# A graph network in one launch: parameter columns turned by TensorE, a second long-row load of the edge list, and a later start of the packing

## The edit

Three things change, all in the first part of the GCN sum. The eight head vectors of each of `a_src` and `a_dst` (two layers) came in sixteen transfers of 64 values down the partitions, behind a wait for the cleared buffer; now four transfers bring them as rows of 128 into a corner of the `hot` ring, TensorE turns them, and VectorE copies them into place. `mark` compares each entry of `dst` with the next one; the next entries were the same buffer moved by one, with two small transfers for the entry behind each partition's last; now the list, moved by one entry, is loaded into a second buffer (`c_now`) as long rows, and `mark` does its comparisons in another order. The 45 steps begin at group 18 instead of 3.

```diff
--- before.py
+++ after.py
@@ -1161,7 +1161,7 @@
             B["weight"] = [G["ps_rel"], G["ps_as"]]
             own = turn_ps[:, 0:S.NW * HEADS].rearrange("p (w h) -> p w h", h=HEADS)
         N = window_norm(T, K, S, L, layer, FEAT if gat else HID, gat, turn_ps)
-        ready = prepare(T) if prepare else None
+        ready = prepare(T, B["hot"]) if prepare else None
         Q = squeeze(T) if squeeze else None
 
         def between(name, eng, idx_staged):
@@ -1281,6 +1281,7 @@
 
     def clear(dve):
         dve.memset(a_now[:, :], -1)
+        dve.memset(c_now[:, :], -1)
         dve.memset(b_now[:, :], 0).then_inc(cleared, 1)
 
     def load(sp):
@@ -1288,10 +1289,8 @@
         rows = P - 1
         sp.dma_start(a_now[0:rows, 0:LP], dst[0:rows * LP].rearrange("(p e) -> p e", p=rows)).then_inc(listed, 16)
         sp.dma_start(a_now[rows:P, 0:rest], dst[rows * LP:E].rearrange("(a e) -> a e", a=1)).then_inc(listed, 16)
-        with M.nc.allow_non_contiguous_dma(reason="the entry after each partition's last"):
-            nexts = dst[LP:rows * LP].rearrange("(p e) -> p e", e=LP)
-            sp.dma_start(a_now[0:rows - 1, LP:LP + 1], nexts[:, 0:1]).then_inc(listed, 16)
-        sp.dma_start(a_now[rows - 1:rows, LP:LP + 1], dst[rows * LP:rows * LP + 1].rearrange("(a e) -> a e", a=1)
+        sp.dma_start(c_now[0:rows, 0:LP], dst[1:rows * LP + 1].rearrange("(p e) -> p e", p=rows)).then_inc(listed, 16)
+        sp.dma_start(c_now[rows:P, 0:rest - 1], dst[rows * LP + 1:E].rearrange("(a e) -> a e", a=1)
                      ).then_inc(listed, 16)
         sp.dma_start(b_now[0:rows, 0:LP], src[0:rows * LP].rearrange("(p e) -> p e", p=rows)).then_inc(listed, 16)
         sp.dma_start(b_now[rows:P, 0:rest], src[rows * LP:E].rearrange("(a e) -> a e", a=1)).then_inc(listed, 16)
@@ -1299,20 +1298,19 @@
     def mark(dve, link):
 
         d, s, c, e = [v[:, 0:LP] for v in (a_now, b_now, c_now, d_now)]
-        after = a_now[:, 1:LP + 1]
         dve.wait_ge(listed, 96)
         dve.tensor_copy(first_d[:, :], a_now[:, 0:1])
-        dve.tensor_tensor(e, s, d, ALU.is_equal)
-        yield
-        link(dve.tensor_tensor(c, after, d, ALU.not_equal))
+        link(dve.tensor_tensor(e, c, d, ALU.is_lt))
+        yield
+        link(dve.tensor_reduce(cols[:, 1:2], e, AX, ALU.add))
+        yield
+        link(dve.tensor_tensor(c, c, d, ALU.not_equal))
+        yield
+        link(dve.tensor_tensor(e, s, d, ALU.is_equal))
         yield
         link(dve.tensor_tensor(e, e, c, ALU.mult))
         yield
-        dve.tensor_reduce(cols[:, 0:1], e, AX, ALU.add)
-        yield
-        link(dve.tensor_tensor(c, after, d, ALU.is_lt))
-        yield
-        link(dve.tensor_reduce(cols[:, 1:2], c, AX, ALU.add))
+        link(dve.tensor_reduce(cols[:, 0:1], e, AX, ALU.add))
         yield
         link(dve.scalar_tensor_tensor(out=c, in0=d, scalar=0.0, in1=e, op0=ALU.is_ge, op1=ALU.subtract))
         yield
@@ -1519,7 +1517,7 @@
     def dve_program(dve, idx_staged):
         link = Chain(dve, step)
         past = [(NG + 1, 1, void_dve(dve, link))] if NG2 < NG else []
-        return ([(3, 45, squeeze_dve(dve, link)), (84, 9, leads(dve, link)), (base + 10, 1, judge(dve, link))] +
+        return ([(18, 45, squeeze_dve(dve, link)), (84, 9, leads(dve, link)), (base + 10, 1, judge(dve, link))] +
                 [(at, 6, block_dve(dve, link, t, idx_staged)) for t, at in enumerate(starts)] + past)
 
     def landed(sp):
@@ -1752,10 +1750,10 @@
                 finish_dve=finish_dve, finish_act=finish_act)
 
 
-def prepare_weights(T, M, K, S, gats):
-
-    names = "loaded cleared turned taken headed placed".split()
-    loaded, cleared, turned, taken, headed, placed = [M.sem("prep_" + n) for n in names]
+def prepare_weights(T, M, K, S, gats, room):
+
+    names = "loaded cleared columns spaced turned taken headed placed".split()
+    loaded, cleared, columns, spaced, turned, taken, headed, placed = [M.sem("prep_" + n) for n in names]
     jobs = []
     for n, (W, a_src, a_dst) in enumerate(gats):
         F = W.shape[0]
@@ -1763,18 +1761,15 @@
         jobs.append((n, W, a_src, a_dst, F, KP, F // KP, T.sb(f"prep_wt{n}", [P, 2, F]),
                      T.sb(f"prep_heads{n}", [P, 2, 2 * HEADS])))
 
+    pairs = room[0:2, 0, :, :].rearrange("j (n q) p -> j n q p", q=2)
+
     def sp_program(sp):
+        for n, W, a_src, a_dst, F, KP, KF, wt, heads in jobs:
+            for q, a in enumerate((a_src, a_dst)):
+                sp.dma_start(pairs[:, n, q, :], a.rearrange("(j i) f -> j (i f)", i=2)).then_inc(loaded, 16)
         sp.wait_ge(cleared, 1)
-        with M.nc.allow_non_contiguous_dma(reason="a head's 64 values down the partitions"):
-            for n, W, a_src, a_dst, F, KP, KF, wt, heads in jobs:
-                sp.dma_start(K["w_in"][n][0:KF, :, 0:FEAT], W.rearrange("(k p) f -> p k f", p=KF)
-                             ).then_inc(loaded, 16)
-                for h in range(HEADS):
-                    rows = slice(HID * (h % 2), HID * (h % 2) + HID)
-                    for q, a in enumerate((a_src, a_dst)):
-                        col = q * HEADS + h
-                        sp.dma_start(heads[rows, h // 2, col:col + 1],
-                                     a[h:h + 1, :].rearrange("a f -> f a")).then_inc(loaded, 16)
+        for n, W, a_src, a_dst, F, KP, KF, wt, heads in jobs:
+            sp.dma_start(K["w_in"][n][0:KF, :, 0:FEAT], W.rearrange("(k p) f -> p k f", p=KF)).then_inc(loaded, 16)
 
     def dve_program(dve, ps):
         for n, W, a_src, a_dst, F, KP, KF, wt, heads in jobs:
@@ -1782,6 +1777,16 @@
                 dve.memset(K["w_in"][n][KF:P, :, :], 0.0)
             ins = dve.memset(heads[:, :, :], 0.0)
         ins.then_inc(cleared, 1)
+        dve.wait_ge(cleared, 1)
+        dve.wait_ge(columns, 1)
+        for n, W, a_src, a_dst, F, KP, KF, wt, heads in jobs:
+            at = 2 * P + 4 * n
+            for j in range(2):
+                for i in range(2):
+                    rows = slice(HID * i, HID * i + HID)
+                    to = heads[rows, j, :].rearrange("p (q h) -> p q h", q=2)[:, :, 2 * j + i]
+                    ins = dve.tensor_copy(to, ps[0][rows, at:at + 4].rearrange("p (q j) -> p q j", q=2)[:, :, j])
+        ins.then_inc(spaced, 1)
         m = q = 0
         for n, W, a_src, a_dst, F, KP, KF, wt, heads in jobs:
             for j in range(2):
@@ -1796,7 +1801,13 @@
                                 ).then_inc(placed, 1)
 
     def pe_program(pe, ps):
-        pe.wait_ge(loaded, 16 * (1 + 2 * HEADS) * len(jobs))
+        pe.wait_ge(loaded, 16 * 3 * len(jobs))
+        for n in range(len(jobs)):
+            for q in range(2):
+                at = 2 * P + 4 * n + 2 * q
+                mm = pe.transpose(ps[0][:, at:at + 2], pairs[:, n, q, :], K["ident"][0:2, 0:2])
+        mm.then_inc(columns, 1)
+        pe.wait_ge(spaced, 1)
         m = q = 0
         for n, W, a_src, a_dst, F, KP, KF, wt, heads in jobs:
             for j in range(2):
@@ -1951,7 +1962,7 @@
         dst_now = nc.dram_tensor("dst_now", (S.NG2 * GE,), I32).ap()
         mod_now = nc.dram_tensor("mod_now", (S.NG2, GE), BF16).ap()
         build_edges(nc, "gcn_", T, K, S, src, table0, mod_rows, HID, False, K["spread_ok"], 0, S.NG,
-                    lambda U: prepare_weights(U, T, K, S, [g[0:3] for g in gats]),
+                    lambda U, room: prepare_weights(U, T, K, S, [g[0:3] for g in gats], room),
                     lambda U: take_loops_out(U, T, K, S, src, dst, src_now, dst_now, mod_now))
         for n, (W, a_src, a_dst, bias, gamma, beta) in enumerate(gats):
             L = f"gat{n}_"
```

## What the kernel has to compute

```python
def _gcn_conv(x, src, dst, W, b, n):
    deg = jax.ops.segment_sum(jnp.ones_like(dst, jnp.float32), dst, n)
    dinv = jax.lax.rsqrt(jnp.maximum(deg, 1.0))
    norm = dinv[src] * dinv[dst]
    h = x @ W
    out = jax.ops.segment_sum(h[src] * norm[:, None], dst, n)
    return out + b

def _gat_conv(x, src, dst, W, a_src, a_dst, b, n):
    h = (x @ W).reshape(n, H, HID)                 # H = 4, HID = 64
    alpha_s = jnp.einsum('nhc,hc->nh', h, a_src)   # a_src, a_dst: (4, 64)
    alpha_d = jnp.einsum('nhc,hc->nh', h, a_dst)
    e = alpha_s[src] + alpha_d[dst]
    e = jnp.where(e > 0, e, NEG_SLOPE * e)
    emax = jax.ops.segment_max(e, dst, n)
    w = jnp.exp(e - emax[dst])
    wsum = jax.ops.segment_sum(w, dst, n)
    att = w / wsum[dst]
    out = jax.ops.segment_sum(att[:, :, None] * h[src], dst, n)
    return out.reshape(n, H * HID) + b
...
h = jax.nn.relu(_gcn_conv(x, src, dst, W_gcn, b_gcn, n))
h = _batch_norm(h, g0, beta0)
h = _gat_conv(h, src, dst, W1, a_src1, a_dst1, b1, n)
```

## Baseline

| | |
|---|---|
| time, median of 3 runs | 7819.01 us (7817.83 to 7819.31) |
| the profiled execution's own time | 7814.09 us |
| span of its profile | 7812.3 us |
| TensorE / VectorE / ScalarE / GpSimd busy | 59% / 61% / 20% / 63% of the span |
| granted TensorE clock, mean | 0.873 |
| `gcn_rows` gathers on GpSimd (L809) | 1614, 967 ns each |
| first GCN group on VectorE | 357.4 us |
| VectorE waits for `out_flat`'s loads, until | 421.8 us |

### Profiler output for the unedited kernel

One profiled execution on the slowest core, in us unless ns is written; L12 is line 12 of the kernel. 1 busy time (PEld: TensorE's weight loads), 2 busy tenths in 40 slices (PEclk: granted clock), 3 DMA queues, 4 the chain that ended last, 5 costly groups with the idle time before them and its releaser, 6 DMA issues. The chain is left out here.

```text
span 7812.3 us, 158820 instructions
## 1 busy us (share of the span) xinstructions
PE 4617.4 (59%) x24533; PEld 3706.4 (47%) x24534; DVE 4737.8 (61%) x12100; ACT 1597.3 (20%) x6879; POOL 4909.0 (63%) x5135
## 2 busy tenths in 40 slices
PE   4423444444444666666666656666666665799993
PEld 3323333333334444444444444444444443589993
DVE  8643222222223777777777777777777787764445
ACT  4400000000002111111111141111111112553331
POOL 0167777777774777777777727777777775025552
PEclk9999999999999787778777777877778787799997
DMA  6401111111113555555555535555555554412226
GB/s 228 158 23 44 29 31 29 29 29 29 29 29 89 132 140 139 138 139 139 139 137 138 135 104 140 139 138 139 139 139 138 137 140 119 132 64 70 70 70 225
DMA packets 523646, 830.85 MB, mean 106 GB/s; under 512 B 147580, under 2 KB 374015, under 8 KB 516149
## 3 DMA queue, kind: packets, MB, share of 16 engines
q0 software_dynamic: 219840, 518.83, 25.4%
q1 hardware_dynamic: 260958, 274.56, 11.7%
q10 hardware_dynamic: 42006, 30.02, 1.2%
HBM read 727.57 MB, written 84.14 MB: 104 GB/s over the span
## 5 line engine op out<-in xcount | busy, mean ns | idle before, releaser
L809 POOL DMA_INDIRECT gat_rows<-gat_table,gat_idx x3096 | 2939.0, 949 | 1003.6 <-issue 901.0
L935 PE MATMUL gat_ps_sum<-gat_msg,gat_hot 128*128 128x260 f32 x6336 | 2182.7, 504 | 1074.4 <-DVE feat L955 1070.7
L935 PEld LDWEIGHTS gat_ps_sum<-gat_msg,gat_hot 128*128 128x128 f32 x6336 | 1501.7, 249 | 1442.1 <-DVE gat_msg L991 1100.7
L809 POOL DMA_INDIRECT gcn_rows<-gcn_table,gcn_idx x1614 | 1561.5, 967 | 840.5 <-issue 519.7
L935 PE MATMUL gcn_ps_sum<-gcn_rows,gcn_hot 128*128 128x64 f32 x3328 | 810.5, 426 | 1245.5 <-issue 679.2
L935 PEld LDWEIGHTS gcn_ps_sum<-gcn_rows,gcn_hot 128*128 128x128 f32 x3328 | 740.6, 328 | 1326.0 <-issue 866.5
L955 DVE SCALAR_TENSOR_TENSOR feat<-gcn_ps_sum,in_first,feat 128x64 f32 x416 | 118.0, 284 | 1434.2 <-PE gcn_ps_sum L935 1431.0
L918 PEld LDWEIGHTS gat_ps_near<-gat_tab,gat_hot_t 128*128 128x128 bf16 x6336 | 260.9, 102 | 745.0 <-issue 503.6
L918 PE MATMUL gat_ps_near<-gat_tab,gat_hot_t 128*128 128x24 bf16 x6336 | 296.3, 178 | 431.9 <-DVE gat_hot L967 427.4
L967 DVE TENSOR_TENSOR gat_hot<-gat_count,mod_t 128x512 f32<-128x512 f32 x792 | 539.5, 681 | 1.2
L991 DVE TENSOR_TENSOR gat_msg<-gat_rows,gat_ps_as 128x1024 f32<-128x1024 f32 x396 | 479.0, 1210 | 49.0 <-issue 47.9
(11 more groups left out here) (378 smaller groups left out, 6513.4 us busy)
## 6 DMA issues: line engine op xcount, KB each, us to landing
gat_mod<-mod_now SPq DMA_DIRECT2D x792, 128.0 KB
gat_ahead<-gat_table SPq DMA_DIRECT2D x6144, 1.0 KB
gi_mods<-mod_rows SPq DMA_DIRECT2D x52, 1024.0 KB, 4.6
gcn_ahead<-gcn_table ACTq DMA_DIRECT2D x3200, 0.2 KB
gcn_ahead<-gcn_table SPq DMA_DIRECT2D x3200, 0.2 KB
gat_rows<-gat_table,gat_idx POOLq DMA_INDIRECT x3096
gat_ahead<-gat_table ACTq DMA_DIRECT2D x3072, 1.0 KB
gcn_rows<-gcn_table,gcn_idx POOLq DMA_INDIRECT x1614, 2.4
```

Source lines behind the costliest of these rows:

```text
L809: pool.indirect_dma_start(B["rows"][:, j, k, :], None, table, bass.IndirectOffsetOnAxis(ap=B["idx"][:, j, k:k + 1], axis=0)).then_inc(rows ...
L935: mm = pe.matmul(B["ps_sum"][b][:, 0:width], B["hot"][:, j, k, :], rhs, start=(k == 0), stop=(k == CH - 1))
```

## Forecast, written ahead of the run

GpSimd's gathers were taken to bound the GCN sum, with group 18 waiting for SyncE's loads. Group 18 at 34 - 9 - 2 = +23 us and packing steps at +14 gave +37: 7856 us, range 7834 to 7870.

## Measured

Change in run time: +0.6%.

| | before | after |
|---|---|---|
| time, median | 7818.75 us (7817.83 to 7819.31) | 7865.56 us (7862.52 to 7870.34) |
| ratio, 95% interval | | 1.006 (1.0049 to 1.0072) |
| the profiled execution's own time, span | 7814.09, 7812.3 us | 7870.34, 7868.6 us |
| GpSimd busy | 4909.0 us | 4924.6 us |
| first GCN product on TensorE | 358.1 us | 352.2 us |

The change costs 46.8 us, 0.6%. The last GCN gather starts 46.6 us later, and the stages behind the sum are not touched, so the GCN sum accounts for it. (The part from the last GCN gather to the end of the span differs from one profile to the next: it is 5373.9 us before and 5383.6 us after, and lies between 5372.6 and 5383.6 us in all six traces of this document. So a time and the rows of its profile can differ by some 10 us.)

What follows compares the result with a forecast made beforehand.

Steps and rivals of the forecast that it cites:

- The landing of the list loads decides: Start of the GCN sum: when SyncE's queued loads land sets group 18's start; VectorE's hold at group 3 does not.
- The third load costs 34 us at group 18, less 2 for the 4-byte transfers that it replaces: SyncE's queue before group 18: an added 825 KB load on one DMA engine, +34 us; shed 4-byte loads, -2 us.
- The loads start 9 us sooner: SyncE's queue before the list loads: sixteen column issues of 0.6 us go, so the loads start about 9 us sooner.
- Together, group 18 starts 23 us later: GCN sum at group 18: third load, earlier start and shed 4-byte loads sum to 34 - 9 - 2 = +23 us.
- Fifteen packing steps leave the time spent waiting, at 0.9 us each: +14 us: GCN sum after group 18: fifteen VectorE steps now slow gathers where GpSimd has no slack, 15 x 0.9 = +14 us.
- The strongest way to a time that is not slower: SyncE's list loads: third load on another DMA engine, group 18 9 us sooner, steps take 14 back, kernel ends at 7824 us.

## Afterwards

### Why the prediction was right in direction and short in size

The main cause of the 46.8 us: the third 825 KB load of the edge list stands ahead of SyncE's row numbers in the queue, all three loads run on one of the sixteen DMA engines, and so the rows for group 18 come 32 us later; GpSimd waits for them, and it bounds the GCN sum (behind the packing it issues a gather of 0.95 us every 1.25 us). The other 14 us are packing steps on VectorE that slow GpSimd's gathers and no longer lie in time spent waiting. The forecast was 7856 us in a range of 7834 to 7870; 7865.56 us were measured.

- **The landing of the list loads decides, and not VectorE's wait for them at group 3, which the later packing removes.** Right. The kernel before with only the later start lost that wait and was 21.5 us slower (7835.43 against 7813.89); GpSimd's pauses of 36.5 and 9.4 us became one of 58.6 us ahead of group 22. The changed kernel with the packing's start put back at group 3 had the wait again and was faster (7838.15 us, against about 7861 us by the ratio of the changed kernel).

- **The third load costs 34 us at group 18, less 2 for the 4-byte transfers that it replaces.** Right: with the long rows as the only change the first row fetch came 33.3 us later (456.21 against 422.91 us) and the kernel took 36.1 us more. In a window without gathers the loads ran at 25 GB/s with a DMA share of 0.06, 1/16 of the engines. The Trainium skill, "DMA: Bandwidth & Descriptors", section "Why a DMA increments its semaphore by 16 and not by 1", has the rule: a transfer issued by SyncE is spread over the largest number of engines, up to 16, that divides the slowest dimension of both of its sides, and "127 partitions" is its example for one engine. The trace agrees: with each load cut into 112 and 15 rows the window of the loads showed 225 GB/s, gathers included, with a DMA share of 0.94, the first fetch came at 357.27 us in place of 455.42, and the kernel took 7765.99 us, the fastest of all.

- **The loads start 9 us sooner.** Right: 340.53 against 349.35 us. Two kernels that differ in the head columns alone differ by 8.3 us at the first fetch, 6.8 us at the last gather and 12 us between their medians, so this part of the change is a gain.

- **Together, group 18 starts 23 us later.** This is the term that was mis-sized: it measured +32.1 us (532.98 against 500.87). The forecast gave the loads of the new kernel nearly the pace of the old ones. But in the kernel before, VectorE's wait had stopped the groups, so that the second half of the loads ran with the DMA engines to themselves; without it, GpSimd's gathers and ScalarE's fetches of single rows run beside the loads almost to their end. The queue of the loads moved 22.6 GB/s beside both, 24.4 beside ScalarE's rows alone and 26.3 beside neither. With the packing's start put back at group 3 the first fetch came at 447.87 us, 7.5 us sooner than in the changed kernel; with only two loads the later start cost 3.7 us (426.65 against 422.91). So the later packing gained nothing ahead of group 18 and slowed the transfers that the group was waiting for. These 7.5 us are most of the 9 us that were missing; the third load and the earlier start each came out within 1.5 us of the forecast. How the loss splits between gathers and single rows is known from the three rates alone, about half and half; no kernel ran with only one of them.

- **Fifteen packing steps leave the time spent waiting, at 0.9 us each: +14 us.** Right. From the first gather for group 22 to the last gather took 1934.8, 1933.1 and 1931.5 us in the three kernels with one-engine loads that start the packing at group 3, and 1949.3 and 1945.9 us in the two that start it at group 18: 11 to 18 us more, 14.5 between the kernels before and after. The traces agree gather by gather. From group 22 to the end of the packing, gathers of over 1.1 us in place of 0.95 number 30 in the kernel before, 25.8 us too long in all, and 41 in the kernel after, 38.1 us too long. Every one of them overlaps a packing step. GpSimd's busy time in the whole span rose by 15.6 us (4909.0 to 4924.6). Here some of the kernel after:

```profile
567.10 0.94 POOL L809 DMA_INDIRECT gcn_rows<-gcn_table,gcn_idx  x1 [0.30 <-issue]
568.35 0.94 POOL L809 DMA_INDIRECT gcn_rows<-gcn_table,gcn_idx  x1 [0.30 <-PE gcn_ps_sum L935]
569.34 1.94 DVE L1319 SCALAR_TENSOR_TENSOR gcn_out_flat<-gcn_out_flat,gcn_out_first_d 128x1664 int32<-128x1664 int32 x1
569.60 2.50 POOL L809 DMA_INDIRECT gcn_rows<-gcn_table,gcn_idx  x1 [0.31 <-issue]
572.41 0.94 POOL L809 DMA_INDIRECT gcn_rows<-gcn_table,gcn_idx  x1 [0.30 <-issue]
573.65 0.95 POOL L809 DMA_INDIRECT gcn_rows<-gcn_table,gcn_idx  x1 [0.30 <-issue]
573.96 1.88 DVE L1321 TENSOR_REDUCE gcn_out_most_s<-gcn_out_flat 128x1 f32<-128x1664 int32 x1
574.91 0.96 POOL L809 DMA_INDIRECT gcn_rows<-gcn_table,gcn_idx  x1 [0.31 <-issue]
...
682.75 1.93 POOL L809 DMA_INDIRECT gcn_rows<-gcn_table,gcn_idx  x1 [0.30 <-issue]
682.86 1.00 DVE L1333 TENSOR_SCALAR gcn_out_flat<-gcn_out_flat 128x1664 int32<-128x1664 int32 x1
```

The gather that starts at 569.60 us, inside a VectorE operation with two inputs in SBUF, takes 2.50 us in place of 0.94 and ends 0.8 us behind that operation; the one at 574.91 us, beside a reduction of the same length with one input, takes 0.96, and so do the gathers beside all four reductions (0.94 to 0.96 us). The Trainium skill, "SBUF — State Buffer", says in its section "SBUF: two separate sides" that VectorE and GpSimd share a pair of ports which one of them holds for a whole instruction, and names VectorE operations with two SBUF inputs among those that take it, against a GpSimd operation that reads SBUF. The trace agrees for these operations (a gather reads its row numbers from SBUF). Two inputs are not the whole condition: the gather at 682.75 us, beside a shift-and-mask step with one input, takes 1.93 us and ends 0.8 us behind it as well. No run here took the ports away, so that they are the mechanism is argued; that the steps slow the gathers, the reductions excepted, is measured.

- **The strongest way to a time that is not slower: the third load runs on another DMA engine beside the first two.** It did not. The queue moved 22.6 GB/s with three loads in it and 26.3 with two, in both cases with the share of one engine, and the third load came on top of the others (+33.3 us).

### What to carry to other kernels

Ask of a wait not how long it is but which event sets the next start behind it: here VectorE's wait at group 3 and SyncE's row numbers waited for the same queue, and taking away the first only moved GpSimd's pause (in the kernel before it ended at 427 us, in the kernel after at 536 us). Look at the row count of every large load: 127 partitions gave 25 GB/s, 112 and 15 gave 225 with the gathers beside them, and a DMA share of 0.06 beside a blocked queue is the sign of it. The load added here ahead of a small one that others wait for cost its full duration, and the fifteen packing steps were nearly free in time that was spent waiting anyhow. The 7765.99 us belong to the cut loads and not to the change as such; the kernel before with its loads cut was not run.

### What the runs showed of the hardware that was not expected

A load that runs on one DMA engine is slowed by the small transfers beside it, though the DMA engines as a whole are nearly idle (a share of 0.20): it moved 26.3 GB/s alone, 24.4 beside ScalarE's fetches of single rows, and 22.6 beside these and GpSimd's gathers. And cutting three loads into six, which adds three issues of 0.4 to 0.7 us to SyncE's queue, cut the time from the first load's issue to the first row fetch from 115 to 17 us (340.5 to 455.4 against 340.6 to 357.3).
